# Attention scores on TensorE: masks as the stationary side, in three column tiles

## The chip, the core and the metric

The kernel runs on one core of a Trainium2 chip. The metric is device time in microseconds (us) of one execution; smaller is better. A core has TensorE (PE: matmuls, with its weight loads listed apart as PEld), VectorE (DVE), ScalarE (ACT), GpSimd (POOL) and SyncE (SP, which issues the DMAs), each with its own queue of instructions; they wait for each other by semaphores.

## The reference

Four layers, each added to its input, on x of shape (4, 256, 128) and a condition vector of 128 per batch element:

1. A local attention with 16 heads of 64. With q, k = x @ WQ + bq, x @ WK + bk, each token looks at four keys: one made from the condition (ak), and k of the token before, of itself and of the one after. scores = (q . key) / 8, softmax over the four, weighted sum (values: av from the condition, and the same three k), then @ WO + bo.
2. A plain recurrence over the 256 tokens: h = tanh(x @ Wx + b + h @ Wh).
3. An LSTM over the 256 tokens.
4. A mixture of four experts with two chosen by a gate, and a shared expert (128 to 512 to 128, gelu).

All of it is in float32. The change concerns the three scores of layer 1, the sums over 64 channels of q times a shifted k.

## The kernel before

Everything lies with channels on the 128 partitions and tokens on the free axis. The 256 steps are cut into eight chunks of 32 steps; with 4 batch elements a chunk is 128 tokens. The program is a software pipeline written out by hand: `iteration(i, ...)` has 32 slots, and in slot s of iteration i every engine gets its part of LSTM step 32i+s, of the recurrence's step 22 further on, of the attention of chunk i+2, and of the experts of chunk i-1. Iterations -2 and -1 have no LSTM, iteration -2 has no recurrence either; iterations 0 to 5 have an attention part; experts start in iteration 1. `Fori(2, NCHUNK - 3)` runs iterations 2 to 4 in a loop.

In one slot TensorE's queue holds, in this order: the LSTM step (L541, L545: 12 small f16 matmuls, 4 columns streamed), the recurrence's input (`rec_input`, L516 and L518, in slots 10 and 26), its step (L558, L560), the attention's part, the experts' part (`hidden`, L572; `expert_out`, L584), and the LSTM's input projection (`lstm_input`, L525, in slots 11 to 14 and 28 to 31). The next LSTM step waits for h_hi of this one, which comes back by way of ScalarE (L717), VectorE (L1036, L1039), ScalarE (L730) and VectorE (L1043).

The attention's part in iterations 0 to 5 (`attention_slots`, L72): k and q projections of the eight channel blocks in slots 0 to 7 (`project_kq`, L459, L466; ScalarE and VectorE copy them out), products q times the three shifted k on POOL in slots 4 to 11 (`products`, L759, five buffers), score blocks in slots 8 to 15 (`scores`, L480), softmax on VectorE from slot 16 on (`softmax_shift`, L967), the weights turned in slot 21 (`turn_weights`, L488), and then spread over the channels, applied and projected out. Experts have two hidden matmuls in each of the slots 0 to 9, none in slots 10 to 15, and output matmuls from slot 16 on. Iterations -2 and -1 have other slots: scores in 2 to 9 and 1 to 8, softmax from 11 and 9 on.

A score block is three f32 matmuls, one for each shift j. The products, 128 channels by 128 tokens, are the stationary side, and a mask of two columns (`head_of_s`: which of the block's two heads a channel belongs to) is streamed, so that two columns of scores come out with tokens on the partitions, where the softmax wants them. A f32 matmul is two instructions (passes) in the trace, each with a weight load. The score columns lie in one PSUM bank with the k projection (k_bank; h_bank for the first two chunks, `early`), which is why the first block of a chunk waits for the last copy of k (`k_ready`). `score_done` counts blocks; POOL's products wait for it five blocks later.

## Time and profile before

| | us |
|---|---|
| median of 3 runs | 585.42 |
| lowest, highest | 581.47, 586.25 |
| the profiled execution, its own time | 588.37 |
| its span, first to last instruction | 586.6 |
| TensorE busy in the span (matmul) | 524.2 (89%) |
| VectorE, ScalarE, GpSimd busy | 322.6, 226.1, 180.9 |
| mean granted TensorE clock (1.00 is 2.4 GHz) | 0.600 |

The rows below come from this one execution. Times in a timeline are counted from the start of its span. The end of a matmul is modelled, so the distance from one start to the next says more than the duration; the last pass of a group shows its tail. PEclk is the granted share of TensorE's clock, 1.00 or 0.50 at any one time and a mean over a stretch. Slot boundaries are taken at the start of ScalarE's first LSTM instruction (L717) of a slot.

### The profile page before, as it was taken

The page shows a single profiled execution, that of the slowest core. Times are in us where ns is not written, and L with a number is a line of the kernel's source. Part 1 is how long each engine was busy: PE and PEld are TensorE (multiplying, and loading weights), DVE is VectorE, ACT ScalarE, POOL GpSimd, SP SyncE. Part 2 cuts the span into 40 slices and gives each one's busy share as a digit, 9 for nine tenths or more (in the row PEclk, how much of TensorE's full clock was granted, in tenths as well). Part 3 has the DMA queues.
Part 4 walks back from the last instruction along what each step waited for, and adds up shares of the span by engine and source line. Part 5 has one row for each costly group of instructions (what it writes and reads, how often), then busy time and mean ns, then how long its engine had stood idle before and what let it go on. Part 6 is the DMA issues. An engine that isn't in the chain of part 4 may idle for free.

```text
span 586.6 us, 16467 instructions
## 1 busy us (share of the span) xinstructions
PE 524.2 (89%) x5707; PEld 479.1 (82%) x5707; DVE 322.6 (55%) x1749; ACT 226.1 (39%) x1311; POOL 180.9 (31%) x483
## 2 busy tenths in 40 slices
PE   5959799968999999999999999998999978987793
PEld 5958789957997999889998999898979866876572
DVE  2675136467546764575556564666466444444427
ACT  1212214222734364335533463346243733552242
POOL 0506564325341534152614251334225111100000
PEclk9998555555765575555855585558555555555558
DMA  7700000000000000000000000000000000000001
GB/s 228 219 1 1 1 2 2 1 3 2 2 3 1 2 3 2 2 3 1 0 0 0 0 0 0 0 1 2 2 2 2 1 2 3 1 2 2 1 1 36
DMA packets 8137, 7.84 MB, mean 13 GB/s; under 512 B 1960, under 2 KB 6573, under 8 KB 8077
## 3 DMA queue, kind: packets, MB, share of 16 engines
q1 hardware_dynamic: 8076, 7.07, 4.0%
q8 instruction: 34, 0.56, 0.4%
q14 instruction: 27, 0.21, 0.1%
HBM read 6.54 MB, written 0.52 MB: 12 GB/s over the span
## 4 chain that ended last, share of the span: by engine, by line
PE 67%; DVE 15%; ACT 8%; issue 5%; POOL 3%; DMA 1%; SPq 0%; ACTq 0%; POOLq 0%; DVEq 0%
PE gates_bank L541 10%; PE k_bank L480 10%; PE y_bank L584 8%; PE gates_bank L545 5%; PE h_bank L572 5%; PE k_bank L509 5%; PE k_bank L459 4%; PE y_bank L572 3%; PE gates_bank L525 3%; DVE cell L1039 3%; ACT cell_bank L730 3%; DVE cell_prod L1036 3%; ACT cell L717 3%; DVE h_hi L1043 2%; PE q_bank L466 2%
## 5 line engine op out<-in xcount | busy, mean ns | idle before, releaser
L541 PEld LDWEIGHTS gates_bank<-h_hi,wl_parts 128*128 128x128 f16 x2040 | 90.5, 110 | 60.3 <-DVE h_hi L1043 56.0
L799 POOL TENSOR_TENSOR r_lo<-r_full,r_hi 128x4 f16<-128x4 f32 x256 | 51.7, 202 | 242.3 <-ACT r_full L706 241.2
L541 PE MATMUL gates_bank<-h_hi,wl_parts 128*128 128x4 f16 x2040 | 96.2, 169 | 27.5 <-DVE h_hi L1043 26.6
L1036 DVE SCALAR_TENSOR_TENSOR cell_prod<-cell 128x8 f32<-128x8 f32 x256 | 44.9, 175 | 121.3 <-ACT cell L717 117.4
L717 ACT ACTIVATE cell<-gates_bank 128x16 f32<-128x16 f32 x256 | 47.2, 184 | 148.8 <-PE gates_bank L545 142.5
L584 PE MATMUL y_bank<-gel,fw_s 128*128 128x128 f32 x280 | 92.8, 456 | 0.5
L730 ACT ACTIVATE cell_bank<-cell 128x4 f32<-128x4 f32 x256 | 45.4, 177 | 87.5 <-DVE cell L1039 87.5
L1043 DVE SCALAR_TENSOR_TENSOR h_hi<-cell,cell_bank 128x4 f16<-128x4 f32 x256 | 40.4, 158 | 64.4 <-ACT cell_bank L730 64.4
L759 POOL TENSOR_TENSOR prod<-q_s,kd_s 128x384 f32<-128x384 f32 x64 | 64.3, 1006 | 28.6 <-ACT q_s L663 18.3
L584 PEld LDWEIGHTS y_bank<-gel,fw_s 128*128 128x128 f32 x280 | 70.6, 324 | 1.7 <-ACT y_all L698 1.0
L545 PE MATMUL gates_bank<-h_lo,wl_parts 128*128 128x4 f16 x1020 | 65.8, 169 | 0.0
L480 PE MATMUL k_bank<-head_of_s,prod 128*128 128x2 f32 x288 | 62.9, 335 | 0.8 <-DVE vd_s L962 0.3
L480 PEld LDWEIGHTS k_bank<-head_of_s,prod 128*128 128x128 f32 x288 | 59.8, 301 | 1.3 <-DVE vd_s L962 1.2
L1039 DVE SCALAR_TENSOR_TENSOR cell<-cell_prod 128x4 f32<-128x4 f32 x256 | 52.9, 207 | 8.8
L705 ACT ACTIVATE r_hi<-rec_bank 128x4 f16<-128x4 f32 x256 | 44.7, 175 | 32.1 <-PE rec_bank L560 27.9
L558 PE MATMUL rec_bank<-r_hi,wr_parts 128*128 128x4 f16 x510 | 50.1, 168 | 1.8 <-ACT r_full L706 1.6
L572 PE MATMUL h_bank<-x,fw_s 128*128 128x128 f32 x160 | 47.4, 391 | 1.7 <-DVE x L1029 0.9
L509 PE MATMUL k_bank<-att,wo_s 128*128 128x128 f32 x128 | 46.2, 463 | 0.9 <-POOL att L777 0.9
L545 PEld LDWEIGHTS gates_bank<-h_lo,wl_parts 128*128 128x128 f16 x1020 | 46.7, 105 | 0.0
L1048 DVE TENSOR_TENSOR h_lo<-cell_bank,h_hi 128x4 f16<-128x4 f32 x256 | 41.6, 162 | 8.9
L560 PE MATMUL rec_bank<-r_lo,wr_parts 128*128 128x4 f16 x255 | 42.5, 167 | 1.8 <-POOL r_lo L799 1.4
L706 ACT ACTIVATE r_full<-rec_bank 128x4 f32<-128x4 f32 x256 | 43.3, 169 | 0.0
(193 smaller groups left out, 964.1 us busy)
## 6 DMA issues: line engine op xcount, KB each, us to landing
fw_s<-in_fw SPq DMA_DIRECT2D x10, 256.0 KB
x_in<-in_xT SPq DMA_DIRECT2D x1, 512.0 KB, 3.6
wk_s<-in_wk SPq DMA_DIRECT2D x1, 512.0 KB, 4.3
wv_s<-in_wv SPq DMA_DIRECT2D x1, 512.0 KB, 5.7
wq_s<-in_wq SPq DMA_DIRECT2D x1, 512.0 KB, 5.8
wo_s<-in_wo SPq DMA_DIRECT2D x1, 512.0 KB, 6.0
out_y<-acc SPq DMA_DIRECT2D x1, 448.0 KB, 3.3
spread_f<-in_spread SPq DMA_DIRECT2D x6, 64.0 KB, 4.0
```

Of the source, the lines that this page charges most:

```text
L480: last = pe.matmul(score_ps(c)[:, j, 2 * cb:2 * cb + 2], prod[:, cb % NPROD, j, :], head_of_s[:], start=True, stop=True, skip_group_check= ...
L509: pe.matmul(proj_ps, wo_s[:, cb, :], att[:, cb % NATT, :], start=(cb == 0), stop=(cb == CB - 1)).then_inc(proj_done, 1)
L541: pe.matmul(gates_ps[half][:, gate, col, :], wl_parts[:, part, gate * P:(gate + 1) * P], h_hi[:], start=False, stop=False, skip_group_chec ...
L545: last = pe.matmul(gates_ps[half][:, gate, col, :], wl_parts[:, 0, gate * P:(gate + 1) * P], h_lo[:], start=False, stop=True, skip_group_c ...
L572: pe.matmul(hid_ps[hb % 2], fw1_s[:, n, hb * P:(hb + 1) * P], x2[:, :, :], start=True, stop=True).then_inc(hid_done, 1)
L584: pe.matmul(y_ps(c, n), fw2_s[:, n, hb, :], gel[:, n % NHID, hb, :], start=(hb == 0), stop=(hb == HB - 1)).then_inc(y_done, 1)
L717: act.activation(cell[:, 0:4, :], gates_ps[s // HALF][:, :, s % HALF, :], ACT.Tanh, scale=lstm_back).then_inc(gates_ready, 1)
L730: act.activation(cell_tanh, cell[:, 4, :], ACT.Tanh, scale=0.5).then_inc(cell_tanh_ready, 1)
L759: pool.tensor_tensor(prod[:, cb % NPROD, :, :], repeat_mid(q_s[:, cb, :], 3), window(kd_s[:, cb, :]), ALU.mult).then_inc(prod_ready, 1)
L1036: dve.scalar_tensor_tensor(cell_prod[:], cell[:, 0:2, :], 1.0, cell[:, 3:5, :], ALU.add, ALU.mult).then_inc(cell_prod_ready, 1)
L1039: dve.scalar_tensor_tensor(cell[:, 4, :], cell_prod[:, 1, :], 0.5, cell_prod[:, 0, :], ALU.mult, ALU.add).then_inc(cell_ready, 1)
L1043: dve.scalar_tensor_tensor(h_hi[:], cell[:, 2, :], 1.0, cell_tanh, ALU.add, ALU.mult).then_inc(h_hi_ready, 1)
```

## The change

The roles in the score matmul are exchanged. For each block and shift a mask of 16 columns (`ones_head_s[:, cb, :]`, one column per head, nonzero for the block's two) is the stationary side, and the products are streamed; each shift has its own 32 columns of the array (`tile_position=(0, 32 j)`), and the eight blocks of a chunk are summed in PSUM into 3 x 16 rows, at partitions 0, 32 and 64, by 128 tokens. All three matmuls of a block count on `score_done`. When the last block is done, ScalarE copies the 96 rows into SBUF (`keep_scores`), and one slot later TensorE turns them by a matmul with an identity (`turn_scores`), so that tokens are on the partitions again; the softmax waits for that turn (`score_turned`). In iterations 0 to 5 two blocks stand in each of the slots 8 and 9 and one in each of 10 to 13, the copy in 14, the turn in 15; the softmax keeps its slot. In iterations -2 and -1 there is one block in a slot as before, then the copy and the turn; iteration -1 has its softmax and all behind it one slot later. The mask that is loaded grows from 128 x 2 to 128 x 128, and VectorE clears 256 columns of two PSUM banks instead of 16. The turned weights move to the first 128 columns of their bank.

```diff
-TURN_COL = SCORE_COL + 4 * HEADS
+TOKEN_COL = SCORE_COL + CHUNK
+SCORE_BLOCKS = {8: (0, 1), 9: (2, 3), 10: (4,), 11: (5,), 12: (6,), 13: (7,)}
...
     if isinstance(i, int) and i == -1:
-        return STEPS, 0, 1, 9, 15, 15, 17
+        return STEPS, 0, 1, 10, 16, 16, 18
     return 0, 4, 8, 16, 22, 22, 24
+
+
+def score_blocks(i, s, score_slot):
+
+    if isinstance(i, int) and i < 0:
+        return [s - score_slot] if 0 <= s - score_slot < CB else []
+    return SCORE_BLOCKS.get(s, ())
+
+
+def keep_scores_slot(i, score_slot):
+
+    return score_slot + CB if isinstance(i, int) and i < 0 else max(SCORE_BLOCKS) + 1
...
+        def score_rows_ps(c):
+            return (h_bank if early(c) else k_bank)[0:3 * PART_ROW, SCORE_COL:SCORE_COL + CHUNK]
+
+        def score_tokens_ps(c):
+            return (h_bank if early(c) else k_bank)[:, TOKEN_COL:TOKEN_COL + 3 * PART_ROW]
...
-            sp.dma_start(head_of_s[:], ones_head[:, 0, 0:2]).then_inc(in_q, 16)
+            sp.dma_start(ones_head_s[:], ones_head).then_inc(in_q, 16)
...
             def scores(c, cb):
 
                 if cb == 0:
+                    need(pe, score_rows_ready, c)
...
                 pe.wait_ge(prod_ready, CB * c + cb + 1)
                 for j in range(3):
-                    last = pe.matmul(score_ps(c)[:, j, 2 * cb:2 * cb + 2], prod[:, cb % NPROD, j, :], head_of_s[:],
-                                     start=True, stop=True, skip_group_check=True)
-                last.then_inc(score_done, 1)
+                    pe.matmul(score_rows_ps(c)[PART_ROW * j:PART_ROW * j + HEADS, :], ones_head_s[:, cb, :],
+                              prod[:, cb % NPROD, j, :], start=(cb == 0), stop=(cb == CB - 1), skip_group_check=True,
+                              tile_position=(0, PART_ROW * j)).then_inc(score_done, 1)
+
+            def turn_scores(c):
+
+                if isinstance(c, int) and c == 0:
+                    pe.wait_ge(in_rec, 16 * 8)
+                pe.wait_ge(score_rows_ready, c + 1)
+                need(pe, shifted_ready, c)
+                pe.matmul(score_tokens_ps(c), score_rows[:], identity_s[0:3 * PART_ROW, 0:3 * PART_ROW], start=True,
+                          stop=True, skip_group_check=True).then_inc(score_turned, 1)
...
-                        if 0 <= s - score_slot < CB:
-                            scores(i + 2, s - score_slot)
+                        for cb in score_blocks(i, s, score_slot):
+                            scores(i + 2, cb)
                         if isinstance(i, int) and i == -2 and s in prologue:
                             prologue[s]()
+                        if s == keep_scores_slot(i, score_slot) + 1:
+                            turn_scores(i + 2)
...
+            def keep_scores(c):
+                act.wait_ge(score_done, 3 * CB * (c + 1))
+                need(act, score_turned, c)
+                act.activation(score_rows[:], score_rows_ps(c), ACT.Identity).then_inc(score_rows_ready, 1)
...
-                need(pool, score_done, CB * c + max(cb - NPROD + 1, 0))
+                need(pool, score_done, 3 * (CB * c + max(cb - NPROD + 1, 0)))
...
-                dve.memset(bank[:, SCORE_COL + 3 * HEADS:SCORE_COL + 4 * HEADS], 0.0)
+                dve.memset(bank[:, SCORE_COL:TOKEN_COL + CHUNK], 0.0)
...
-                dve.wait_ge(score_done, CB * c + CB)
+                dve.wait_ge(score_turned, c + 1)
```

## Rows read from the trace of the kernel before

**Rows 1.** The page, the chain of waits by line, shares of the span.

```profile
PE gates_bank L541 10%; PE k_bank L480 10%; PE y_bank L584 8%; PE gates_bank L545 5%; PE h_bank L572 5%; PE k_bank L509 5%; PE k_bank L459 4%; PE y_bank L572 3%; PE gates_bank L525 3%; DVE cell L1039 3%; ACT cell_bank L730 3%; DVE cell_prod L1036 3%; ACT cell L717 3%; DVE h_hi L1043 2%; PE q_bank L466 2%
```

**Rows 2.** Windows, iteration 3: slots 0-3, 4-7, 16-23; stretch, length, busy, PEclk.

```profile
core 0: us, PE busy (x) PEld busy (x) DVE busy (x) ACT busy (x) POOL busy (x), PEclk, DMA share, GB/s
268.40:278.00 9.60, 9.34 (x95) 9.09 (x94) 5.07 (x29) 6.12 (x28) 1.52 (x6) 0.53 0.00 1
278.00:284.58 6.58, 6.25 (x94) 5.71 (x92) 4.69 (x28) 5.12 (x30) 4.64 (x8) 1.00 0.00 0
...
300.96:314.35 13.39, 12.45 (x155) 10.35 (x154) 8.90 (x52) 5.81 (x37) 2.82 (x11) 0.50 0.00 0
```

**Rows 3.** Windows, the sum over slots 10-14 of iterations 0 to 5.

```profile
sum 66.40, PE 66.40 PEld 66.36 DVE 26.98 ACT 15.01 POOL 18.31; mean PE 11.07 PEld 11.06 DVE 4.50 ACT 2.50 POOL 3.05
```

**Rows 4.** Windows, slots 8-9 of iterations 0, 1, 2, and sum over six.

```profile
100.30:103.84 3.54, 3.52 (x43) 3.48 (x42) 1.52 (x11) 0.99 (x9) 2.40 (x4) 0.50 0.00 0
161.91:165.36 3.45, 3.37 (x50) 3.34 (x50) 1.55 (x11) 2.07 (x13) 2.40 (x5) 0.92 0.02 5
221.90:226.89 4.99, 4.88 (x51) 4.72 (x50) 1.59 (x11) 2.35 (x13) 2.65 (x5) 0.60 0.00 0
...
sum 23.26, PE 22.50 PEld 22.01 DVE 9.51 ACT 11.78 POOL 14.63; mean PE 3.75 PEld 3.67 DVE 1.58 ACT 1.96 POOL 2.44
```

**Rows 5.** Timeline, slots 13 and 14 of iteration 3, TensorE: start, length, instruction.

```profile
296.55 0.40 PE L541 MATMUL gates_bank<-h_hi,wl_parts 128*128 128x4 f16 x8
...
297.00 1.42 PE L480 MATMUL k_bank<-head_of_s,prod 128*128 128x2 f32 x6
...
298.28 0.67 PE L525 MATMUL gates_bank<-x,wlx_s 128*128 128x64 f32 x2
...
298.74 0.40 PE L541 MATMUL gates_bank<-h_hi,wl_parts 128*128 128x4 f16 x8
...
299.16 0.17 PE L560 MATMUL rec_bank<-r_lo,wr_parts 128*128 128x4 f16 x1
```

**Rows 6.** Timeline, slot 9 of iteration 1, TensorE, clock at 1.00.

```profile
163.61 0.81 PE L480 MATMUL k_bank<-head_of_s,prod 128*128 128x2 f32 x6
164.28 0.47 PE L572 MATMUL h_bank<-x,fw_s 128*128 128x128 f32 x2
```

**Rows 7.** Timeline, iteration -2, TensorE.

```profile
19.28 1.01 PE L422 MATMUL cell_bank<-identity_s,w_max 128*1 128x128 f32 x4
20.23 0.82 PE L459 MATMUL k_bank<-x_in,wk_s 128*128 128x136 f32 x2
20.84 0.64 PE L466 MATMUL q_bank<-x_in,wq_s 128*128 128x128 f32 x2
```

**Rows 8.** Groups of instructions, ScalarE, the copy of the turned weights.

```profile
L681 ACT ACTIVATE alpha_rows<-k_bank 96x128 f16<-96x128 f32 x6 | 1.5, 255 | 0.0
```

**Rows 9.** Timeline, iteration -2, later.

```profile
23.43 1.28 PE L480 MATMUL h_bank<-head_of_s,prod 128*128 128x2 f32 x6
...
25.59 1.28 PE L480 MATMUL h_bank<-head_of_s,prod 128*128 128x2 f32 x6
...
34.62 3.55 PE L436 MATMUL y_bank<-av,wo_s 128*128 128x4 f32 x16
...
36.10 0.23 DVE L967 TENSOR_REDUCE mx<-h_bank 128x16 f32<-128x64 f32 x1
```

**Rows 10.** Timeline, iteration -1.

```profile
57.50 1.42 PE L480 MATMUL h_bank<-head_of_s,prod 128*128 128x2 f32 x6
...
61.06 0.20 POOL L799 TENSOR_TENSOR r_lo<-r_full,r_hi 128x4 f16<-128x4 f32 x1 [0.57 <-ACT r_full L706]
...
62.46 0.20 POOL L799 TENSOR_TENSOR r_lo<-r_full,r_hi 128x4 f16<-128x4 f32 x1
...
67.02 1.42 PE L480 MATMUL h_bank<-head_of_s,prod 128*128 128x2 f32 x6
...
70.22 0.17 ACT L706 ACTIVATE r_full<-rec_bank 128x4 f32<-128x4 f32 x1
...
71.02 0.17 ACT L706 ACTIVATE r_full<-rec_bank 128x4 f32<-128x4 f32 x1
```

More of the change, by code:

```diff
@@ L179, in program @@
         fw1_s, fw2_s = sb("fw1_s", [P, NET, HID]), sb("fw2_s", [P, NET, HB, P])
-        head_of_s = sb("head_of_s", [P, 2])
+        ones_head_s = sb("ones_head_s", [P, CB, HEADS])
+        score_rows = sb("score_rows", [3 * PART_ROW, CHUNK])
         spread_f, spread_s = sb("spread_f", [PARTS, CB, P]), sb("spread_s", [PARTS, CB, 3, P], F16)
@@ L259, in q_ps @@
             return (gates_bank[1] if early(c) and (c == 1 or cb % 2) else q_bank)[:, 0:CHUNK]
+        def score_rows_ps(c):
+            return (h_bank if early(c) else k_bank)[0:3 * PART_ROW, SCORE_COL:SCORE_COL + CHUNK]
+        def score_tokens_ps(c):
+            return (h_bank if early(c) else k_bank)[:, TOKEN_COL:TOKEN_COL + 3 * PART_ROW]
         def score_ps(c):
-            return (h_bank if early(c) else k_bank)[:, SCORE_COL:SCORE_COL + 4 * HEADS].rearrange("p (j h) -> p j h", j=4)
+            tokens = (h_bank if early(c) else k_bank)[:, TOKEN_COL:TOKEN_COL + 4 * PART_ROW]
+            return tokens.rearrange("p (j h) -> p j h", j=4)[:, :, 0:HEADS]
         def turned_ps(c):
-            return (h_bank if early(c) else k_bank)[0:PARTS, TURN_COL:TURN_COL + CHUNK]
+            return (h_bank if early(c) else k_bank)[0:PARTS, 0:CHUNK]
         def spread_ps(c, cb):
@@ L289, in program @@
         prod_ready, score_done = sem("prod_ready"), sem("score_done")
+        score_rows_ready, score_turned = sem("score_rows_ready"), sem("score_turned")
         mx_ready, shifted_ready, expd_ready, den_ready, rden_ready = (sem(n) for n in ("mx_ready", "shifted_ready", "expd_ready", "den_ready", "rden_ready"))
@@ L709, in iteration @@
                 experts = experts_of(i)
-                key_slot, softmax_slot, spread_slot = attention_slots(i)[0], attention_slots(i)[3], attention_slots(i)[4]
+                key_slot, prod_slot, score_slot, softmax_slot, spread_slot, apply_slot, out_slot = attention_slots(i)
                 for s in range(STEPS):
@@ L735, in iteration @@
                             query(1, next_block(i, s))
+                        if s == keep_scores_slot(i, score_slot):
+                            keep_scores(i + 2)
                         if s == softmax_slot + 1:
```

## The prediction

> **What bounds the kernel now.** I read the chain of waits first. By line, the old score matmuls (L480) hold 10% of the span there, as much as the first part of the LSTM step (L541) [rows 1]. So TensorE's order of work sets the end, and the scores stand in it. The next question is in which slots they cost something, and that the windows by slot answer. In slots 16 to 23 of iteration 3, where nothing heavy stands beside the LSTM step, eight slots take 13.39 us, 1.67 each [rows 2]: that is the floor, the turn from TensorE to ScalarE, VectorE and back. In slots 10 to 14, which hold one score block and one f32 input matmul each, TensorE is busy all of the time, and the 30 slots of six iterations take 66.40 us, 2.21 each [rows 3]; ScalarE is busy for 15.01 of these 66.40. So TensorE bounds these slots, 0.54 above the floor. In slots 8 and 9 (score block and two hidden matmuls) the twelve slots take 23.26 us [rows 4], 1.94 each, but unevenly: 1.73 where the granted clock was 0.92, 2.50 where it was 0.60, and 1.77 in iteration 0, which has no hidden matmuls.
>
> The timeline of one slot gives the pieces at the low level of the clock (0.50, which is 1.2 GHz): the score block starts at 297.00 and the f32 matmul behind it at 298.28, so a block costs 1.28 us, 0.21 for each of its six passes (a f32 matmul is two passes); the f32 matmul costs 0.46 until the next LSTM step starts at 298.74; LSTM step and recurrence together take 0.45 from 296.55 to 297.00 [rows 5]. These three make 2.19. At the high level (2.4 GHz) the block takes 0.67 [rows 6]. A block is dear although only 2 columns are streamed, since each pass loads 128 f32 columns of products as the stationary side.
>
> **The change part by part.** *The score block.* The stationary side becomes 16 columns, the streamed side 128. What a pass then costs is shown by the two matmuls with 1 stationary and 128 streamed f32 columns: four passes in 1.01 us, 0.20 to 0.21 each once the tail of the last one is off [rows 7]. So a pass stays at 0.21: the roles are exchanged, and in a single file the block would again take 1.28. The gain hangs on the three column tiles running beside each other, which no row of before shows. Ends for a block: 0.43 (all three tiles at once, each with two passes behind one another) and 1.28 (none). I take 0.85: instructions start in order, the second pass of a tile waits for the first on the same tile, and the first pass of the next tile can lie beside it, so six passes become four pass times of 0.21. Two blocks behind one another (slots 8 and 9) become seven, 1.49 us, or 0.75 at the high level.
>
> *The switch.* Call d what a slot loses by going into column tiles and out again, the extra semaphore increments included. Lower end 0. The nearest row for a change between unlike matmuls is the f32 matmul before the LSTM step, 0.46 instead of 0.43, so 0.03 [rows 5]. Upper end, if the engine must run empty on both sides: on entry the 0.17 of the last small matmul instead of a pitch of 0.03, so 0.14 [rows 5]; on exit the tail of a f32 matmul, 0.64 less 0.43, so 0.21, and the start from empty, 0.61 between 20.23 and 20.84 instead of the 0.45 of 136 columns, so 0.16 [rows 7]. That is 0.5. I take 0.1, near the row of 0.03 but above it, since that row changes no tile.
>
> *Slots 10 to 13*, 24 of them: each falls from 2.22 to 2.22 - 1.28 + 0.85 + d = 1.79 + d, a gain of 0.43 - d: together 10.3 - 24d. *Slot 14*, six of them, loses its block and falls from 2.19 to the floor: 3.1. *Slots 8 and 9*, twelve of them, now hold two blocks: in three iterations at the high level 0.75 instead of 0.64 to 0.67 in a slot that TensorE fills, 0.1 + d each; in iterations 2 and 5, partly at the low level, 0.15 + d; in iteration 0 1.49 instead of 1.28, 0.2 + d. Together a loss of 1.6 + 12d. Sum of the six iterations: -11.8 + 36d.
>
> *The copy and the turn.* The copy of 96 rows on ScalarE (0.26, by the copy of the turned weights, [rows 8]) stands in slot 14, in an engine that is idle three quarters of it [rows 3]; uncovered it would cost 8 x 0.26 = 2 us. The turn is one f32 matmul, 0.43, in slot 15, where a block of 1.28 stood; that slot was at the floor and stays there. Behind the turn in TensorE's queue stands the next LSTM step; what it waits for was written a slot earlier, so I give the wait nothing. VectorE's softmax now waits for the turn in slot 16, with the next LSTM step's elementwise work queued behind it; the turn is over by then.
>
> *Loads, memsets, products.* SP's queue keeps its length; one transfer grows from 1 to 64 KB, ahead of the weights of the recurrences, behind matmuls that wait for other transfers anyway. VectorE's larger memsets lie in the same stretch. POOL gets no new instruction, and every block still has its product two slots or more ahead. I price these at 0; if the transfer came late it would be tenths of a microsecond, once.
>
> *The two iterations before the LSTM.* In the first, a slot takes 2.16 us (23.43 to 25.59) and TensorE fills it [rows 9]; six of them get 0.43 - d shorter, so that VectorE's chain of scales, right behind which the softmax started at 36.10, ends 2.6 - 6d earlier. But the scores now go through the copy and a turn that stands in TensorE's queue behind the 3.55 us of L436, and VectorE's softmax has to wait for it [rows 9]: 0.85 for the last block, about 3.4 of L436, 0.43 of turn and 0.2 of tail give back 2.3. Net -0.3 + 6d. In the second, blocks start every 1.59 us (57.50 to 67.02, six steps); POOL's own round, from one r_lo to the next with a product between, is 1.40 [rows 10], so at most 0.19 in each of seven steps, 1.2, is to be had. Against that the softmax stands a slot later, and the copy and turn take the scores through two recurrence steps of 0.80 (70.22 to 71.02) [rows 10]: 1.6 to 1.7 more. Net +0.5 + 2d. Both together 0.2 + 8d.
>
> **Sum.** -11.6 + 44d, with d = 0.1 -7.2 us. The profiled execution took 588.37 (span 586.6 and 1.8 around it), 0.5% above the median of 585.42; the sum makes it 581.2, and the median 578.2. I predict 578.
>
> **Rivals.** (1) *The switch empties the engine.* The place is every slot with a score block, the price is d. From d = 0.26 on the change is no longer faster; at 0.5 the sum is +10.4: 596, slower than before. For it: PE's rows show tails and starts of that size whenever the engine stands empty [rows 7]. Against: no row shows a switch. The Trainium skill ("TensorEngine Tiling (Array Packing)", Key Properties) states that changing the tiling mode drains TensorE; by that rule d lies near its upper end, and no row here tests it.
>
> (2) *The tiles run one behind another.* Then slots 10 to 13 keep 1.28 and lose d (+2.4), slot 14 still gives 3.1, slots 8 and 9 carry two full blocks (six at the high level +0.74, four mixed ones about +1.1, two in iteration 0 +1.35: +11.5), and the two early iterations lose 5: +16, 601. If TensorE keeps the high level there, 24 x 0.65 come back, and it is 586.
>
> (3) *More than forecast.* Either all three tiles run at once (0.43 + d): then slots 10 to 13 reach the floor, 24 x 0.54 + 3.1 less nothing in slots 8 and 9, and the early part gives one more: about -17, 568. Or the clock stays high for longer: it was granted 0.53 in slots 0 to 3 of iteration 3, with four f32 matmuls a slot on the engine, 1.00 in slots 4 to 7 [rows 2], 0.92 in the mean of slots 8 and 9 of iteration 1 [rows 4], and 0.50 through the score slots. If it held through slots 10 to 13 in five iterations, these 20 slots would reach the floor (0.12 + d more each), and slot 9 of two iterations would gain half a microsecond: 5 to 6 us, 572. The Trainium skill ("TensorE: Matmul & The Clock Gate", Part 3, Measured speedup vs the span model) gives a factor of 2.38 for three column tiles; by it a block would be an estimated 1.28 / 2.38 = 0.54 us, and the sum that of the first of these two.
>
> (4) *No change that can be told.* d between 0.13 and 0.26: 579.5 to 585.
>
> **How the numbers follow.** A difference under 1% (579.5 to 591.3) can hardly be told from none here. Chances: forecast with d up to 0.13, 574 to 579.5: 0.30; rival 4: 0.14; rival 3, 567 to 574: 0.20; rival 1, 585 to 596: 0.24, half of it under 591; rival 2: 0.12, a quarter of it under 591. So faster 0.50, same 0.29, slower 0.21. The range goes from 568 to 596: it leaves out the first form of rival 3 in part and the upper half of rival 2. The likeliest case alone spans 574 to 580.
>
> **What would show it.** Right: slots 10 to 13 at 1.8 to 1.9 us, slot 14 at 1.66, a block of six passes 0.85 to 0.95 long in the timeline, slots 8 and 9 up by 0.1 to 0.4 each, the softmax of the first chunk at about 36.4. Wrong: a gap of tenths ahead of the first tile pass or of the f32 matmul behind the last (rival 1); passes 0.21 apart through a whole block (rival 2); the granted clock at 1.00 in slots 10 to 13, or these slots at 1.65 (rival 3). ScalarE's copy or VectorE's softmax among the long waits would show that the new steps aren't hidden.

## The result, and the profile after

The changed kernel takes 563.08 us (median of four runs, 561.99 to 565.10), the kernel before 585.66 on the same chip: a ratio of 0.963, 95% interval 0.958 to 0.969. That is 22.6 us less, where 7.2 were forecast, and it lies under the low end of the range, 568. The profiled execution took 562.49 (span 560.7), so the two profiles lie 25.9 apart. Times and ratios leave out one run, of the old roles in the new slots (596.75 us), that lay over 1.5% above the fastest of its kernel. In the two profiles the difference stands as follows; a stretch is the sum of its slots over iterations 0 to 5, from one LSTM activation on ScalarE to the next.

| stretch | before | after | difference | forecast |
|---|---|---|---|---|
| up to the first LSTM step | 86.93 | 83.03 | -3.9 | +1.0 |
| slots 0 to 3 | 53.78 | 50.31 | -3.5 | 0 |
| slots 8 and 9 | 23.26 | 20.34 | -2.9 | +2.8 |
| slots 10 to 14 | 66.40 | 50.64 | -15.8 | -11.0 |
| all else | | | +0.2 | 0 |

The chain of waits by line, on the page of after. The scores are now L503:

```profile
PE gates_bank L573 11%; PE y_bank L616 9%; PE gates_bank L577 6%; PE h_bank L604 5%; PE k_bank L541 4%; DVE cell L1080 4%; ACT cell_bank L769 3%; PE k_bank L481 3%; DVE cell_prod L1077 3%; DVE h_hi L1084 3%; PE y_bank L604 3%; ACT cell L756 3%; PE gates_bank L557 3%; PE k_bank L503 3%; PE q_bank L488 2%
```

The old scores held 10% of that chain [rows 1], the new ones hold 3%. Neither the copy (L710) nor the softmax (L1008) is in the list.

The timeline of slot 13 of iteration 3, TensorE, at a granted clock of 0.50, beside [rows 5]:

```profile
277.82 0.17 PE L592 MATMUL rec_bank<-r_lo,wr_parts 128*128 128x4 f16 x1
277.92 0.62 PE L503 MATMUL k_bank<-prod,ones_head_s 128*16 128x128 f32 x6
278.47 0.69 PE L557 MATMUL gates_bank<-x,wlx_s 128*128 128x64 f32 x2
279.02 0.37 PE L573 MATMUL gates_bank<-h_hi,wl_parts 128*128 128x4 f16 x8
```

From the start of the block to the f32 matmul behind it pass 0.55 us; it was 1.28. The forecast had 0.85 and 0.1 of switch. Ahead of the block stands a gap: 0.10 from L592 to L503, where L573, L577, L590 and L592 follow one another within hundredths of a microsecond.

The windows of slots 10 to 14, the rows of iterations 0 and 3 and the sum (columns as in [rows 2]; [rows 3] is the sum of before):

```profile
99.68:108.14 8.46, 7.86 (x115) 5.76 (x114) 4.39 (x26) 2.67 (x22) 3.00 (x8) 0.50 0.01 2
...
272.67:281.25 8.58, 7.32 (x114) 5.39 (x115) 4.42 (x26) 2.77 (x22) 3.22 (x8) 0.68 0.00 0
...
sum 50.64, PE 44.13 PEld 32.44 DVE 26.33 ACT 16.42 POOL 18.70; mean PE 7.35 PEld 5.41 DVE 4.39 ACT 2.74 POOL 3.12
```

30 slots in 50.64 us are 1.69 each: the floor of [rows 2]. Iteration 0 shows that this holds at the low level of the clock too (0.50 through all five slots, 1.69 each). Before, the same slots of iteration 0, also at 0.50, took:

```profile
103.84:114.83 10.99, 10.99 (x121) 10.99 (x120) 4.52 (x26) 2.48 (x21) 2.97 (x8) 0.50 0.01 1
```

At one and the same clock that is a gain of 2.5 us, against 2.6 in the mean of the six iterations. In these slots the gain is not the clock's.

The windows of slots 8 and 9, iterations 0, 2 and 5 and the sum, beside [rows 4]:

```profile
96.40:99.68 3.28, 3.17 (x55) 2.10 (x54) 1.51 (x11) 0.99 (x10) 2.35 (x4) 0.50 0.00 0
...
211.84:215.22 3.38, 3.26 (x62) 2.64 (x60) 1.58 (x11) 2.13 (x13) 2.39 (x5) 1.00 0.03 5
...
385.95:389.54 3.59, 3.22 (x63) 2.76 (x63) 1.72 (x12) 2.09 (x13) 2.35 (x4) 1.00 0.00 0
sum 20.34, PE 19.39 PEld 15.57 DVE 9.51 ACT 11.52 POOL 14.15; mean PE 3.23 PEld 2.59 DVE 1.58 ACT 1.92 POOL 2.36
```

Two blocks instead of one stand in each of these slots, and yet the slots are shorter, 1.70 us. The column behind POOL's, the granted clock, is at 1.00 in iterations 1 to 5; before, iteration 2 had 0.60 [rows 4] and iteration 5 had 0.78:

```profile
408.21:412.53 4.32, 4.00 (x49) 3.92 (x50) 1.72 (x12) 2.17 (x13) 2.40 (x4) 0.78 0.00 0
```

These two iterations give 2.3 of the 2.9 us (4.99 to 3.38 and 4.32 to 3.59), and there the clock changed with the kernel. The other four, where it was nearly the same before and after (0.50 in iteration 0, 0.92 to 0.95 and then 1.00 in the others), give 0.6.

The timeline of slot 8 of iteration 3, TensorE, clock at 1.00, with two blocks in one row (x12):

```profile
269.16 0.16 PE L592 MATMUL rec_bank<-r_lo,wr_parts 128*128 128x4 f16 x1
269.44 0.62 PE L503 MATMUL k_bank<-prod,ones_head_s 128*16 128x128 f32 x12
269.99 0.49 PE L604 MATMUL h_bank<-x,fw_s 128*128 128x128 f32 x2
```

The pair and the way out of it take 0.55 us; 0.75 was forecast for the passes alone. The starts of its twelve passes, read singly from the same trace, show why:

```
269.439 .446 .453 | .558 .565 .572 | .668 .674 .681 | .777 .783 .790
```

Three passes start 7 ns apart, then the next three 0.11 us later. The first three are the first passes of the three tiles, the next three their second passes, and so on: a block is two pass times, not four. The records bear this out: an increment of a semaphore stands on the second pass of a matmul, and here it stands on starts four to six and ten to twelve. In the order of the program first and second passes would alternate.

Two things lie outside the slots. The first is the prologue; the timeline of iteration -2, TensorE and VectorE:

```profile
30.39 0.59 PE L451 MATMUL cell_bank<-scale_one,ones_row 1*128 1x4 f32 x2 [3.65 <-DVE scale_one L942]
...
30.90 0.62 PE L503 MATMUL h_bank<-prod,ones_head_s 128*16 128x128 f32 x6
...
31.45 3.58 PE L458 MATMUL y_bank<-av,wo_s 128*128 128x4 f32 x16
...
34.89 0.72 PE L513 MATMUL h_bank<-identity_s,score_rows 96*128 96x96 f32 x2
...
35.72 0.23 DVE L1008 TENSOR_REDUCE mx<-h_bank 128x16 f32<-128x64 f32 x1 [2.07 <-PE h_bank L513]
```

The turn (L513) stands behind the 3.58 us of L458, and VectorE waits 2.07 us for it: the added wait of the forecast is there. Still the softmax begins at 35.72, 0.38 before that of [rows 9], where the forecast with d = 0.1 had it 0.3 later. The second is iteration -1, where a block stood every 1.59 us [rows 10]. The timeline of before, TensorE, POOL and VectorE:

```profile
55.47 1.28 PE L480 MATMUL h_bank<-head_of_s,prod 128*128 128x2 f32 x6 [0.56 <-POOL prod L759]
...
61.51 0.99 POOL L759 TENSOR_TENSOR prod<-q_s,kd_s 128x384 f32<-128x384 f32 x1 [0.25 <-issue]
...
68.47 0.23 DVE L967 TENSOR_REDUCE mx<-h_bank 128x16 f32<-128x64 f32 x1 [13.17 <-PE h_bank L480]
```

and of after:

```profile
54.67 0.41 PE L503 MATMUL h_bank<-prod,ones_head_s 128*16 128x128 f32 x6 [0.56 <-POOL prod L800]
...
57.18 0.52 PE L503 MATMUL h_bank<-prod,ones_head_s 128*16 128x128 f32 x6 [0.76 <-POOL prod L800]
...
58.67 0.99 POOL L800 TENSOR_TENSOR prod<-q_s,kd_s 128x384 f32<-128x384 f32 x1 [0.24 <-issue]
...
63.18 0.62 PE L503 MATMUL h_bank<-prod,ones_head_s 128*16 128x128 f32 x6 [0.31 <-POOL prod L800]
...
65.43 0.22 DVE L1008 TENSOR_REDUCE mx<-h_bank 128x16 f32<-128x64 f32 x1 [10.93 <-PE h_bank L513]
```

From 57.18 to 63.18 are five rounds of 1.20 us in the mean, under the 1.40 that the prediction took for POOL's own round. By these rows 0.8 of the 3.9 us lie ahead of the iteration's first block (54.67 instead of 55.47) and 3.0 between it and the last (8.51 instead of 11.55). The granted clock from 55 to 60 us was 0.73 and before 0.56, so a part of these is the clock's.

### The profile page after: what moved, and what is told of

It reads as the page before. It is cut to its first block, busy times and chain, and to the rows that moved or that the text cites. A ratio compares the mean times of both kernels' runs of the same rounds, so it can differ in the third digit from the quotient of the medians.

```text
span 560.7 us, 16534 instructions
## 1 busy us (share of the span) xinstructions
PE 479.6 (86%) x5723; PEld 411.3 (73%) x5723; DVE 323.7 (58%) x1749; ACT 225.7 (40%) x1319; POOL 180.3 (32%) x483
## 4 chain that ended last, share of the span: by engine, by line
PE 60%; DVE 19%; ACT 10%; issue 6%; POOL 3%; DMA 1%; ACTq 0%; SPq 0%; DVEq 0%; POOLq 0%
PE gates_bank L573 11%; PE y_bank L616 9%; PE gates_bank L577 6%; PE h_bank L604 5%; PE k_bank L541 4%; DVE cell L1080 4%; ACT cell_bank L769 3%; PE k_bank L481 3%; DVE cell_prod L1077 3%; DVE h_hi L1084 3%; PE y_bank L604 3%; ACT cell L756 3%; PE gates_bank L557 3%; PE k_bank L503 3%; PE q_bank L488 2%
## 5 line engine op out<-in xcount | busy, mean ns | idle before, releaser
L573 PEld LDWEIGHTS gates_bank<-h_hi,wl_parts 128*128 128x128 f16 x2040 | 81.7, 106 | 75.1 <-DVE h_hi L1084 70.5
L573 PE MATMUL gates_bank<-h_hi,wl_parts 128*128 128x4 f16 x2040 | 95.3, 169 | 36.0 <-DVE h_hi L1084 34.8
L800 POOL TENSOR_TENSOR prod<-q_s,kd_s 128x384 f32<-128x384 f32 x64 | 64.0, 1001 | 28.4 <-ACT q_s L697 14.7
L577 PE MATMUL gates_bank<-h_lo,wl_parts 128*128 128x4 f16 x1020 | 66.3, 169 | 0.0
L590 PE MATMUL rec_bank<-r_hi,wr_parts 128*128 128x4 f16 x510 | 50.0, 168 | 1.8 <-ACT r_full L745 1.6
L604 PE MATMUL h_bank<-x,fw_s 128*128 128x128 f32 x160 | 45.4, 376 | 1.6 <-DVE x L1070 0.9
L577 PEld LDWEIGHTS gates_bank<-h_lo,wl_parts 128*128 128x128 f16 x1020 | 46.2, 105 | 0.1
L592 PE MATMUL rec_bank<-r_lo,wr_parts 128*128 128x4 f16 x255 | 42.5, 167 | 1.3 <-POOL r_lo L840 0.7
L815 POOL TENSOR_TENSOR pair<-term 128x128 f32<-128x128 f32 x64 | 29.2, 456 | 41.5 <-DVE term L1046 31.7
L590 PEld LDWEIGHTS rec_bank<-r_hi,wr_parts 128*128 128x128 f16 x510 | 37.0, 109 | 5.3 <-ACT r_full L745 2.6
```

What stands on the lines that cost most here:

```text
L573: pe.matmul(gates_ps[half][:, gate, col, :], wl_parts[:, part, gate * P:(gate + 1) * P], h_hi[:], start=False, stop=False, skip_group_chec ...
L577: last = pe.matmul(gates_ps[half][:, gate, col, :], wl_parts[:, 0, gate * P:(gate + 1) * P], h_lo[:], start=False, stop=True, skip_group_c ...
L590: pe.matmul(dst, wr_parts[:, part, :], r_hi[:], start=False, stop=False, skip_group_check=True)
L604: pe.matmul(hid_ps[hb % 2], fw1_s[:, n, hb * P:(hb + 1) * P], x2[:, :, :], start=True, stop=True).then_inc(hid_done, 1)
L800: pool.tensor_tensor(prod[:, cb % NPROD, :, :], repeat_mid(q_s[:, cb, :], 3), window(kd_s[:, cb, :]), ALU.mult).then_inc(prod_ready, 1)
```

## The experiments

The runs of a group share a chip and the runs of the kernel before; ratios are to that kernel, with 95% intervals.

**One tile.** What are the three tiles worth beside each other? All three shifts go to the first column tile.

```diff
-                    pe.matmul(score_rows_ps(c)[PART_ROW * j:PART_ROW * j + HEADS, :], ones_head_s[:, cb, :],
+                    pe.matmul(score_rows_ps(c)[0:HEADS, :], ones_head_s[:, cb, :],
...
-                              tile_position=(0, PART_ROW * j)).then_inc(score_done, 1)
+                              tile_position=(0, 0)).then_inc(score_done, 1)
```

> All three shifts go to the same 32 columns of the array and the same 16 PSUM rows (the shifts' sums are mixed, so the scores of shifts are not kept apart). Theory A, that the gain is the three tiles running side by side: the six passes of a block start 0.21 us apart at the low clock level (0.11 at the high one), a block takes 1.28 (0.64) again, and the time goes up from 563 to 570 if the clock stays high through slots 10 to 13, to 585 if it doesn't. Rival B, that the narrow stationary side or the new slots made the gain: 563 within 2 us.

572.16 us (569.55 to 575.76), 0.978 (0.973 to 0.983). The windows of slots 8 and 9, sum, and of slots 10 to 14, iteration 3 and sum:

```profile
sum 30.80, PE 29.92 PEld 24.66 DVE 9.54 ACT 11.13 POOL 15.04; mean PE 4.99 PEld 4.11 DVE 1.59 ACT 1.85 POOL 2.51
```
```profile
281.81:290.06 8.25, 7.49 (x113) 5.88 (x113) 4.26 (x26) 2.87 (x23) 2.98 (x7) 1.00 0.00 0
...
sum 49.18, PE 44.66 PEld 35.49 DVE 25.73 ACT 16.77 POOL 17.78; mean PE 7.44 PEld 5.92 DVE 4.29 ACT 2.80 POOL 2.96
```

In single file the pair takes 1.41 us in the timeline of slot 8, and slots 8 and 9 need 30.80 instead of 20.34. Slots 10 to 14 stay at the floor all the same, because the clock was granted 1.00 there, where it had 0.50 to 0.68 with tiles side by side. Theory A is right, near the 570 that it had for a clock that stays high. So the tiles side by side give 9.1 us of the 22.6 (572.16 less 563.08): 10.5 in slots 8 and 9 and 3.5 in the early part (iteration 0 starts at 86.53 instead of 83.03), less what the single file takes back in other slots (1.5 in slots 10 to 14, 1.0 in slots 0 to 3). The other 13 us the exchanged roles give without them, since with the high clock the single file reaches the floor as well.

**No tile.** What does going into column tiles and out again cost? The mask of all 128 columns is stationary over the whole array, one shift behind another into the same 128 rows.

```diff
-                    pe.matmul(score_rows_ps(c)[PART_ROW * j:PART_ROW * j + HEADS, :], ones_head_s[:, cb, :],
-                              prod[:, cb % NPROD, j, :], start=(cb == 0), stop=(cb == CB - 1), skip_group_check=True,
-                              tile_position=(0, PART_ROW * j)).then_inc(score_done, 1)
+                    pe.matmul(score_wide_ps(c), ones_head_s[:],
+                              prod[:, cb % NPROD, j, :], start=(cb == 0), stop=(cb == CB - 1),
+                              skip_group_check=True).then_inc(score_done, 1)
```

> The masks of all blocks (128 columns) are the stationary side of a matmul over the whole array, without tiles (128 rows of sums, shifts mixed). Against the run with one tile this leaves out only the switch into and out of column tiles. If the switch empties the engine (0.3 us or more a slot) this run is 5 us or more faster than that one; if it costs under 0.1 us, they are within 3 us. Theory A: block 1.28 at the low level, time 565 to 585.

571.17 us (568.12 to 572.22), 0.975 (0.971 to 0.979). Slots 8 and 9, sum of the windows:

```profile
sum 29.61, PE 28.72 PEld 28.47 DVE 9.50 ACT 11.13 POOL 15.09; mean PE 4.79 PEld 4.75 DVE 1.58 ACT 1.85 POOL 2.52
```

Against one tile (30.80) that is 1.19 us less in twelve slots with the same number of passes: 0.10 a slot. It stands where a switch should stand. The ends of slot 8 of iteration 3 in the two timelines, one tile first and no tile second:

```profile
279.25 0.16 PE L592 MATMUL rec_bank<-r_lo,wr_parts 128*128 128x4 f16 x1
279.35 0.28 PE L503 MATMUL k_bank<-prod,ones_head_s 128*16 128x128 f32 x1
```
```profile
277.49 0.16 PE L595 MATMUL rec_bank<-r_lo,wr_parts 128*128 128x4 f16 x1
277.51 0.36 PE L506 MATMUL k_bank<-prod,ones_head_s 128*128 128x128 f32 x1
```

0.10 us from the last small matmul to the first tile pass, 0.02 to the first pass over the whole array. The sums understate this, for the two runs differ in more than the switch: in slot 8 the way in is covered by a wait in both (0.28 and 0.27), and at the high level the passes of the one tile start 0.109 us apart, those over the whole array 0.1115. The way out of the pair, read singly in slot 8, is 0.20 us from the last start with the tile and 0.12 without. So a switch with nothing to cover it comes to some 0.08 on the way in and 0.09 on the way out, 0.17 at the high level.

**Four columns.** What do the scores still cost, and does streaming 128 columns help by keeping the clock up? Only 4 of the 128 tokens are streamed.

```diff
-                    pe.matmul(score_rows_ps(c)[PART_ROW * j:PART_ROW * j + HEADS, :], ones_head_s[:, cb, :],
-                              prod[:, cb % NPROD, j, :], start=(cb == 0), stop=(cb == CB - 1), skip_group_check=True,
+                    pe.matmul(score_rows_ps(c)[PART_ROW * j:PART_ROW * j + HEADS, 0:B], ones_head_s[:, cb, :],
+                              prod[:, cb % NPROD, j, 0:B], start=(cb == 0), stop=(cb == CB - 1), skip_group_check=True,
```

> Only the first 4 of 128 columns are streamed in each score matmul (scores of the first step of a chunk alone; the others stay zero). Theory C, that streaming the products is what keeps the clock high for longer after the change: the high level lasts 10.2 us again as before the change, rises about 9 us into an iteration, slots 0 to 3 take 9.6 us again, and the time is 563 to 568 although the score work is nearly gone. If the clock has nothing to do with it: high level 13.7 to 17.1 us as with the change, time 561 to 563.

560.00 us (559.30 to 560.98), 0.957 (0.955 to 0.960). Slots 10 to 14, iteration 3 and sum:

```profile
271.98:280.82 8.84, 6.98 (x114) 5.96 (x115) 4.41 (x26) 2.77 (x22) 3.21 (x8) 0.50 0.00 0
...
sum 51.17, PE 40.09 PEld 34.03 DVE 26.29 ACT 16.40 POOL 18.60; mean PE 6.68 PEld 5.67 DVE 4.38 ACT 2.73 POOL 3.10
```

That is a little under both ranges. All the streaming that is left is worth 3 us. The clock falls sooner (0.50 in these slots of iteration 3, 0.68 with 128 columns), and the slots stay at the floor within half a microsecond: with the tiles side by side the longer stretch of high clock gives next to nothing in slots 10 to 14.

**Old roles, new slots.** The kernel before with only the new places of the blocks, two each in slots 8 and 9.

```diff
-                        if 0 <= s - score_slot < CB:
-                            scores(i + 2, s - score_slot)
+                        for cb in score_blocks(i, s, score_slot):
+                            scores(i + 2, cb)
```

> The kernel before with only the new places of the score blocks (two in slots 8 and 9, one in 10 to 13). Theory A: slots 14 and 15 at the floor give 3.5 us back, slots 8 and 9 carry a second block of 0.65 (high level) or 1.28 (low): +8 to +14, so 590 to 596. Rival B (the places make the gain): 575 or less.

591.40 us (586.19 to 594.59, nine runs), 1.010 (1.006 to 1.013): 1% slower, as its theory A had it. Slots 8 and 9, sum:

```profile
sum 37.96, PE 37.25 PEld 36.69 DVE 9.46 ACT 12.15 POOL 14.99; mean PE 6.21 PEld 6.11 DVE 1.58 ACT 2.03 POOL 2.50
```

The new places cost 14.7 us there (23.26 before) and give back 3.5 in slots 14 and 15 (23.22 to 19.77); by themselves they are a loss. This run and the others also settle slots 0 to 3, whose work the change doesn't touch. Their sums:

```profile
sum 49.73, PE 47.89 PEld 44.94 DVE 29.36 ACT 32.59 POOL 7.65; mean PE 7.98 PEld 7.49 DVE 4.89 ACT 5.43 POOL 1.28
```

That is the old roles in the new slots. It is 53.78 before, 50.31 after, 49.28 with one tile, 53.49 in the next run, which does the same work as after. The stretch moves by 4 us with the place where the clock rises in it, scores or no scores. The -3.5 of the profiles is therefore not a gain of the change; without it they differ by 22.4, and the medians by 22.6.

**Tile by tile.** The step that the forecast's 0.85 rested on was that passes start in the order of the program. In slots 8 and 9 the loop over the shifts goes outside the loop over the two blocks, so that four passes of one tile stand in the program ahead of the next tile's first. (POOL's products wait for a whole pair.)

```diff
-                pe.wait_ge(prod_ready, CB * c + cb + 1)
+                pe.wait_ge(prod_ready, CB * c + cbs[-1] + 1)
                 for j in range(3):
-                    pe.matmul(score_rows_ps(c)[PART_ROW * j:PART_ROW * j + HEADS, :], ones_head_s[:, cb, :],
+                    for cb in cbs:
+                        pe.matmul(score_rows_ps(c)[PART_ROW * j:PART_ROW * j + HEADS, :], ones_head_s[:, cb, :],
```

> The kernel after the change, but in slots 8 and 9 the six matmuls of a pair of blocks are issued tile by tile (first shift of both blocks, second shift of both, third of both) instead of block by block. Theory A (each column tile takes its own passes one behind another and does not wait for what the program has issued to another tile): the last tile still has only four passes behind it, the pair stays at about 0.5 us, and the run takes 562 to 565 us. Rival B (instructions start in the order of the program, and a pass that has to wait for its tile holds all that are behind it): the second block of the first tile holds the second tile back by three passes, and again that of the second tile the third, some six passes of 0.11 us each more in a slot at the high clock, 0.6 us for 12 slots: slots 8 and 9 grow from 20.3 to about 27 us and the run to 569 to 571.

564.16 us (562.42 to 565.58), 0.964 (0.961 to 0.967): the same as the change. Slots 8 and 9, sum of the windows, and slot 8 of iteration 3 in the timeline:

```profile
sum 20.41, PE 19.48 PEld 15.79 DVE 9.49 ACT 11.44 POOL 14.08; mean PE 3.25 PEld 2.63 DVE 1.58 ACT 1.91 POOL 2.35
```
```profile
271.78 0.64 PE L504 MATMUL k_bank<-prod,ones_head_s 128*16 128x128 f32 x12
272.36 0.49 PE L605 MATMUL h_bank<-x,fw_s 128*128 128x128 f32 x2
```

0.58 instead of 0.55, and the starts of the passes again come in threes, 13 to 19 ns apart:

```
271.784 .797 .815 | .903 .916 .935 | 272.012 .026 .044 | .121 .135 .153
```

Again the semaphore's increment stands on starts four to six and ten to twelve, so 271.797 and 271.815 are first passes of other matmuls than 271.784, and the next first passes come at 272.012. In the program the second matmul of the first tile stands before the first matmul of the second tile, and yet a matmul of each tile has started 0.2 us before it. So the passes of a tile wait for their own tile alone. The rival would have needed 0.6 us more a slot; it fell.

**Turn first.** The wait of 2.07 us for the turn in the prologue: TensorE's L458 goes two slots later, behind the turn.

```diff
-                prologue = {MAX_PIECE: weight_maxima, SCALE_PIECE: weight_scales, CB + 2: cond_out}
+                prologue = {MAX_PIECE: weight_maxima, SCALE_PIECE: weight_scales, CB + 4: cond_out}
```

> The kernel after the change, but TensorE's conditioning rows of the prologue (3.6 us of it) stand two slots later, behind the turn of the first chunk's scores instead of before it. In the profile VectorE waits 2.07 us for that turn, and its softmax ends the prologue's chain. Theory: the softmax starts 2 us earlier and the whole run is shorter by about that, 560.5 to 562 us. Rival: what the softmax gains is lost where VectorE then waits for the conditioning rows (or where the projections behind them are late for the second chunk), and the time stays at 563 or grows by up to 2 us.

561.97 us (560.62 to 562.80), 0.960 (0.958 to 0.962). The timeline of iteration -2:

```profile
31.48 0.58 PE L451 MATMUL cell_bank<-scale_one,ones_row 1*128 1x4 f32 x2 [4.53 <-DVE scale_one L942]
...
33.14 0.71 PE L513 MATMUL h_bank<-identity_s,score_rows 96*128 96x96 f32 x2 [0.53 <-ACT score_rows L710]
...
33.64 2.61 PE L458 MATMUL y_bank<-av,wo_s 128*128 128x4 f32 x12
...
34.77 0.23 DVE L1008 TENSOR_REDUCE mx<-h_bank 128x16 f32<-128x64 f32 x1
```

VectorE's softmax starts 3.29 us behind L451, 5.33 in the changed kernel: the wait is gone, 2.04 us of it as expected, though the whole chain began 1.09 later in this execution. Of the medians it moves 2.2 us against the run beside it (tile by tile) and 1.1 against the changed kernel's own; the intervals of the ratios overlap, so its size is not settled by the times. The traces say more: the first LSTM step starts at 81.92 here, and at 80.34 to 81.26 in the three last runs below, which have the turn first too; it starts at 83.03 to 83.51 in the three of the changed kernel's early part (after, tile by tile, and the first run with idle matmuls). In the mean that is 2.3 us, so the 2 us do reach the LSTM.

**Keep busy, in both kernels.** How much of the gain is the clock's, and how much of what is left? Idle matmuls at the end of slots 14 to 31. These two runs change the results: in slots 14, 15 and 28 to 31 the idle matmuls write to a bank in which a sum of the LSTM's gates is open, which is the likely cause but was not tried by itself. The kernel's own instructions are the same.

```diff
+KEEP_BUSY = {14: 3, 15: 3, 16: 3, 17: 3, 18: 3, 19: 3, 20: 3, 21: 3, 22: 3, 23: 3, 24: 2, 25: 2, 26: 2, 27: 2, 28: 2, 29: 2, 30: 2, 31: 2}
...
+            def keep_busy(s):
+                for _ in range(KEEP_BUSY.get(s, 0)):
+                    pe.matmul(gates_bank[1 - s // HALF][:, 4 * HTOK:512], wl_parts[:, 0, 0:P],
+                              wl_parts[:, 0, 0:512 - 4 * HTOK], start=True, stop=True, skip_group_check=True)
...
+                    if do_lstm and do_attn:
+                        keep_busy(s)
```

> The kernel after the change, with idle matmuls added at the end of the slots 14 to 31 of the iterations 0 to 5 (three in slots 14 to 23, two in 24 to 31; 256 columns of f16 each, into columns that nobody reads). They cost nothing where TensorE waits for the recurrence (16 to 23) and about 0.1 to 0.2 us each in slots 24 to 31. Theory: the granted clock goes to its high level before slot 24 and stays there into slot 0, so slots 24 to 31 go from 15.4 us to some 13.5 in five iterations and slots 0 to 3 from 8.4 to 6.7: 15 to 20 us less, 545 to 550 us. Rival: the clock does not stay up through the experts, or rises no earlier, and the idle matmuls only lie on the path: 563 to 575 us. Of the scores it asks: how much of the time that the change left is still the clock's.

> The kernel before the change with the same idle matmuls. If they hold the clock high, slots 24 to 31 and 0 to 3 gain as in the changed kernel (15 to 20 us), and the old scores in slots 8 to 15 take a little under their time at the high clock: 560 to 572 us. If not, 585 to 597 us. The difference between this run and the changed kernel with the same idle matmuls is what the change is worth at one clock: theory, about 18 to 25 us, since a block of six small matmuls costs 0.67 us even at the high clock against 0.22; rival, under 10, if most of what the change gave was the clock's.

The changed kernel with them: 563.06 us (559.94 to 564.92), 0.962 (0.958 to 0.966). The kernel before with them: 584.07 (581.79 to 588.73), 0.999 (0.994 to 1.004). Neither moves, although the mean clock rose from 0.61 to 0.71 and from 0.60 to 0.72. The windows of the changed kernel with idle matmuls, sums over slots 0 to 3, 16 to 23 and 24 to 31:

```profile
sum 42.95, PE 39.91 PEld 36.71 DVE 29.48 ACT 30.48 POOL 7.21; mean PE 6.65 PEld 6.12 DVE 4.91 ACT 5.08 POOL 1.20
...
sum 90.35, PE 83.89 PEld 68.95 DVE 54.69 ACT 33.27 POOL 17.09; mean PE 13.98 PEld 11.49 DVE 9.11 ACT 5.55 POOL 2.85
...
sum 88.85, PE 85.16 PEld 72.74 DVE 62.26 ACT 28.93 POOL 48.22; mean PE 14.19 PEld 12.12 DVE 10.38 ACT 4.82 POOL 8.04
```

Against 50.31, 81.78 and 91.47 in the changed kernel: 7.4 and 2.6 are gained with the high clock in the first and the last, 8.6 are paid for the idle matmuls in the middle. The expected 15 to 20 us did not come. The pair of runs lies 21.0 us apart (584.07 less 563.06), within the 18 to 25 of its theory, but that is luck: the clocks were not alike in the score slots. In slots 10 to 13 it was 0.50 to 0.59 in the kernel before and 0.50 to 0.89 in the changed one. And the idle matmuls of slots 14 and 15 lie on the path in the kernel before, which has a score block there. The sums of these two slots, first the kernel before, then the changed one, both with idle matmuls:

```profile
sum 30.90, PE 30.90 PEld 28.65 DVE 9.10 ACT 6.03 POOL 2.41; mean PE 5.15 PEld 4.78 DVE 1.52 ACT 1.00 POOL 0.40
```
```profile
sum 19.90, PE 19.90 PEld 15.62 DVE 9.05 ACT 7.35 POOL 2.43; mean PE 3.32 PEld 2.60 DVE 1.51 ACT 1.22 POOL 0.41
```

Without them it was 23.22 and 19.68: they cost 7.7 us there in the one and 0.2 in the other. In slots 24 to 31 the kernel before is 4.3 the faster of the two (84.53). So the pair does not show what the change is worth at one clock. The rows that do are those of iteration 0 above, at 0.50 before and after: 2.5 us of slots 10 to 14.

**Fewer idle matmuls.** The same with the turn first, in slots that no open sum shares. The first run has the table below; the second two idle matmuls in each of the slots 18 to 27, the third three in each of 22 to 27.

```diff
-KEEP_BUSY = {14: 3, 15: 3, 16: 3, 17: 3, 18: 3, 19: 3, 20: 3, 21: 3, 22: 3, 23: 3, 24: 2, 25: 2, 26: 2, 27: 2, 28: 2, 29: 2, 30: 2, 31: 2}
+KEEP_BUSY = {20: 3, 21: 3, 22: 3, 23: 3, 24: 2, 25: 2, 26: 2, 27: 2}
```

> The kernel with the turn first, and idle matmuls in fewer slots than before: three each in slots 20 to 23, two each in 24 to 27, into columns of the gates' bank that no sum uses at that time. With them in slots 14 to 31 slots 0 to 3 took 42.95 us instead of 50.3 and slots 24 to 31 88.9 instead of 91.5, but slots 16 to 23 90.3 instead of 81.8. Theory: the clock still rises before the experts end, slots 16 to 23 cost 3 us instead of 8.5, and the run takes 551 to 556 us. Rival: in this shorter stretch the clock rises only in slot 0 as without them, and the idle matmuls cost 3 to 6 us: 562 to 568.

> As the run before, with two idle matmuls each in slots 18 to 27. Theory: two fit beside the recurrence in slots 18 to 22 almost for nothing, the clock rises by slot 26, and slots 24 to 31 and 0 to 3 give 8 to 12 us: 550 to 555 us. Rival: two are too few for the clock to rise early, 562 to 567 us.

> As the run before, with three idle matmuls each in slots 22 to 27 alone. Theory: the clock rises about slot 27 and stays up into slot 3, slots 0 to 3 fall to 43 us while slots 22 to 27 cost 4 to 6 us more at the low clock: 556 to 561 us. Rival: no earlier rise, 565 to 570 us.

563.22 us, 0.959 (0.955 to 0.964); 564.80, 0.963 (0.961 to 0.966); 561.52, 0.959 (0.956 to 0.961). All three lie with their rivals or between the two, none below the turn-first kernel by more than half a microsecond. The third, sums over slots 0 to 3 and 16 to 23:

```profile
sum 51.53, PE 49.84 PEld 46.97 DVE 29.52 ACT 32.90 POOL 7.18; mean PE 8.31 PEld 7.83 DVE 4.92 ACT 5.48 POOL 1.20
...
sum 83.65, PE 74.92 PEld 63.04 DVE 54.27 ACT 32.78 POOL 16.88; mean PE 12.49 PEld 10.51 DVE 9.04 ACT 5.46 POOL 2.81
```

The clock does rise within the experts' slots (granted 0.84 to 0.98 in slots 24 to 31 of iterations 1 to 5; these slots take 89.50 instead of 91.47 over the six iterations), and has fallen again for much of slots 0 to 3 (0.50 to 0.65): they take 51.53 as if nothing had been done, and the idle matmuls pay for themselves at most. The kernel to keep is the one with the turn first.

## Why the prediction was wrong

**What bounds the kernel: right.** TensorE's order of work set the end of the score slots. With the scores taken down to four columns these slots stand at the floor, and nothing else took their place.

**The score block: the step that failed.** The prediction gave a block four pass times, 0.85, because "instructions start in order, the second pass of a tile waits for the first on the same tile". The second half of that is so, the first is not: with the program's order changed inside a pair, the passes still start in threes, one for each tile. A block is two pass times, some 0.4 at the low level (the passes of a tile start 0.19 to 0.21 apart), the lower end that the prediction had named; 0.55 until the f32 matmul behind it, with the way out of the tiles. The Trainium skill ("TensorE: Matmul & The Clock Gate", Part 3, Measured speedup vs the span model) gives 2.38 for three column tiles, with 512 columns streamed; by it the block was an estimated 0.54, and the trace agrees with that: 1.28 to 0.55 is a factor of 2.3.

The miss is 15.4 us (22.6 instead of 7.2). This term is in all three parts of it, but not alone:
- Slots 10 to 14, 4.8 of the miss: 1.69 a slot, the floor, -15.8 instead of -11.0. At 0.85 they would have stayed 0.2 above it. Here the block alone explains it, as iteration 0 shows at an unchanged clock.
- Slots 8 and 9, 5.7 of the miss: -2.9 instead of +2.8. Two blocks and the way out cost less than the one of before, 0.55 instead of 0.64 to 0.67 at the high level, so the sign was wrong. Even rival 3, which had the tiles side by side, put these slots down as "nothing". Only 2.4 of the 5.7 lie in the four iterations with nearly the same clock. The other 3.3 are in iterations 2 and 5, which were put down as a loss of 1.0 and gained 2.3, as the clock stayed high there. Why it stayed high was not tried by itself.
- The early part, 4.9 of the miss: -3.9 instead of +1.0. Here two more terms failed. In iteration -1 one round of 1.40, from one r_lo to the next, was taken for POOL's own, which no shorter block could push down. That round holds an idle 0.25 ahead of its product, and it comes again after the change (0.24) as one among shorter ones, 1.10 to 1.24. In the other rounds of before POOL waited 0.21 to 0.82 for ScalarE's r_full (0.57 in [rows 10]), 0.40 in the mean of six; these waits went, so rounds fell by 0.39 instead of at most 0.19. And the 1.6 to 1.7 put down for copy and turn did not reach the LSTM: the softmax stands 0.8 further behind the last block (2.25 instead of 1.45), but the first LSTM step comes 19.85 after that block, and came 19.91 after it before. In iteration -2 the wait for the turn was on the path as described; turn-first shows it to be 2.04 us.

**The switch: near in size.** d was taken as 0.1; no tile against one tile gives 0.10 a slot by the sums, and 0.17 where nothing covers it. The Trainium skill ("TensorEngine Tiling (Array Packing)", Key Properties) has TensorE drained when the mode changes, and rival 1 priced that at 0.26 to 0.5. A gap ahead of the first tile pass is in the trace (0.10 instead of 0.02), so something of the kind is there; at 0.10 to 0.17 it is under the price that would have decided. This was measured in slots 8 and 9, mostly at the high level. In slot 13 at the low level, entry and block come to 0.10 + 0.55, some 0.2 more than two passes, but that slot is at the floor and loses nothing by it.

**Copy, turn, loads: right in iterations 0 to 5.** The copy takes 0.26, the turn stands in slot 15, and over slots 14 and 15 together the changed kernel takes 19.68 us for twelve slots, 1.64 each. Neither is in the chain's list, and VectorE's softmax waits for the turn only twice, in iterations -2 and -1. The one transfer that TensorE waits for is the condition vector, 6.0 us and before 5.9.

**The rivals.** Rival 1 and rival 4 fell with the time; by d alone rival 4 would have stood, but the block was shorter by more than d was larger. Rival 2 fell with the starts in threes. One tile is rival 2 made real, in its form with the clock at its high level (1.00 in slots 10 to 14), which it priced at 586. It came to 572: slots 8 and 9 lost 7.5 instead of 11.5, the early part was 0.4 shorter instead of 5 longer, and slots 0 to 3 happened to be 4.5 shorter. Rival 3 was the case, in its first form; its 568 missed by the slots 8 and 9 and the early part, both better than it had them. Its second form, the clock, is in the trace beside it: worth nothing in slots 10 to 14, where four columns lose that clock and not the time, but with 2.3 us in slots 8 and 9 of iterations 2 and 5.

**Not settled.** The early part is read from single traces and was not tried by itself: the first LSTM step starts at 85.49 to 86.93 in three traces with the old early part and at 83.03 to 83.51 in three with the new, so its share is 2 to 4 us. How much of it, and of slots 8 and 9, is the clock's is open.

## What to carry to other kernels

When small matmuls go to different column tiles, count the passes of the longest tile, not the order in which they are written: each tile kept to its own queue here, whichever loop was outside. Two blocks in a slot that already stands above its floor can still be a gain if the pair became shorter than the one; work the slot out again instead of adding a loss. And before one round of an engine off the path is taken as a lower bound, look at the rounds beside it: the one of 1.40 us was the exception, and the others held 0.21 to 0.82 of waiting for the very work that was being made shorter. Last, compare stretches at the same granted clock: two kernels with the same mean clock (0.71 and 0.72) had different clocks in the slots in question.

## What was not expected

The three tiles' passes started 7 ns apart and stayed in step over the pair, and with the program's order turned they were 13 to 19 ns apart and still in step, for 0.58 us instead of 0.55. Keeping the array busy with idle matmuls raised the mean granted clock from 0.61 to 0.71 and the time not at all. Slots 0 to 3, with the same work in every kernel, took between 49.3 and 53.8 us over six iterations where no idle matmuls ran, by where the clock rose in them, a term as large as several of those that were worked out.
